# Attention's instruction order from a build-time planner, with paced maximum steps

### What is the reference?

```python
q = einsum('bse,hed->bhsd', x, Wq)           # 16 heads of 16; k and v likewise
scores = einsum('bhsd,bhtd->bhst', q, k) / sqrt(16)
scores = where(tril(ones(s, s)), scores, -inf)
attn = softmax(scores, axis=-1)
out = einsum('bhst,bhtd->bhsd', attn, v)
```

### What was edited?

`attention_order` becomes a greedy planner. It keeps a modelled time for TensorE, ScalarE and VectorE, lists the steps that may come next with the time when each is ready, and takes the one with the shortest wait, by rank among equals. It serves the first, the two middle and the last turn. The max steps have a target for each unit, as before but without rounding, met within a few steps on either side. "copy" now stands right behind the block's last value group, and "lift", "turn" and the value group wherever the plan puts them. The instructions and their number stay.

```diff
--- before.py
+++ after.py
@@ -515,55 +515,172 @@
     return with_lifts(max_stream()[:lead])
 
 
+def score_width(q, u):
+    return 512 - max(u - 4 * q, 0) * P
+def max_width(step):
+    _, b, q, qt, pair, ch = step
+    return (qt + 1) * P if ch == q else 512
+HANDOVER = 0.1
+PE_COST = {"score": 0.01, "mask": 0.06, "lift": 0.25, "turn": 0.5}
+DVE_COST = {"max": 0.15, "lift": 0.43, "negate": 0.3, "place": 1.04, "turn": 0.78, "add": 0.68}
+class Plan:
+    def __init__(self, first, final):
+        self.blocks, self.order = attention_blocks(), []
+        self.units = [(b, q, u) for b, q in self.blocks for u in range(4 * (q + 1))]
+        lead, stream = FIRST_LEAD if first else LEAD, max_stream()
+        self.stream = with_lifts(stream[lead:] + ([] if final else stream[:LEAD]))
+        self.targets = self.step_targets(first)
+        self.extra = NORM_AHEAD if final else {}
+        self.pe = self.act = self.dve = self.cut = self.copied = self.row_free = 0.0
+        self.exp, self.value, self.slot, self.placed = [], [], [0.0, 0.0], {}
+        self.made, self.turns = 0, []
+        through = 0
+        for b, q in self.blocks:
+            through += 8 * (q + 1)
+            if through <= lead:
+                self.placed[b, q] = 0.0
+    def choices(self):
+        out, s, v, n = [], len(self.exp), len(self.value), len(self.units)
+        if s < GRP * n:
+            x, h = divmod(s, GRP)
+            block = self.units[x][:2]
+            if v >= x - 1 and block in self.placed:
+                free = self.exp[s - 3] if s >= 3 else 0.0
+                out.append(("score", max(free, self.placed[block]) + HANDOVER))
+        if v < n and s >= GRP * (v + 1):
+            ready = self.exp[GRP * v + 3]
+            out.append(("value", max(ready, self.copied if self.units[v][2] == 0 else 0.0) + HANDOVER))
+        if self.turns:
+            out.append(("turn", max(self.slot[-2], self.copied) + HANDOVER))
+        if self.stream:
+            kind = self.stream[0][0]
+            if kind == "lift":
+                out.append(("lift", max(self.slot[-2], self.cut) + HANDOVER))
+            elif self.made - self.due() < 6 or s == GRP * n or not out:
+                out.append(("max", self.slot[-2] + HANDOVER))
+        return out
+    def step_targets(self, first):
+        per_batch = len(self.units) // BATCH
+        last_block = per_batch - 4 * QBLK
+        early = 2 * per_batch + 4 - LEAD
+        ramp = ((0, 0), (4, 17), (12, 41), (24, 73))
+        out = []
+        for x in range(len(self.units)):
+            y = x % per_batch + 1
+            if y <= last_block:
+                target = early * y / last_block
+            else:
+                target = early + (2 * per_batch - early) * (y - last_block) / (per_batch - last_block)
+            target += (x // per_batch) * 2 * per_batch
+            if first:
+                target += LEAD - FIRST_LEAD
+                for (x0, m0), (x1, m1) in zip(ramp, ramp[1:]):
+                    if x0 <= x < x1:
+                        target = min(target, m0 + (m1 - m0) * (x + 1 - x0) / (x1 - x0))
+            out.append(target)
+        return out
+    def due(self):
+        x, h = divmod(len(self.exp), GRP)
+        x = min(x, len(self.units) - 1)
+        before = self.targets[x - 1] if x else 0.0
+        return before + (self.targets[x] - before) * h / GRP
+    def rank(self, choice):
+        kind, ready = choice
+        wait = round(max(ready - self.pe, 0.0) / 0.2)
+        if kind == "score":
+            return wait, 0.0 if self.act < self.pe else 3.0
+        if kind in ("max", "lift"):
+            ahead = self.made - self.due()
+            return wait, (1.0 if self.dve - self.pe < 1.0 else 4.0) + (1.5 if ahead > 4 else -1.5 if ahead < -4 else 0.0)
+        return wait, 1.2 if kind == "turn" else 2.0
+    def score(self):
+        x, h = divmod(len(self.exp), GRP)
+        b, q, u = self.units[x]
+        width = score_width(q, u)
+        self.pe += width / 2400 + PE_COST["score"] + (PE_COST["mask"] if u >= 4 * q else 0.0)
+        begin = max(self.act, self.pe + HANDOVER, self.value[x - 2] + HANDOVER if x >= 2 and h == 0 else 0.0)
+        self.act = begin + 0.12 + width * 0.00077
+        self.exp.append(self.act)
+        self.order.append(("score", b, q, u, h))
+        if h == GRP - 1:
+            self.order += self.extra.get(x, [])
+    def products(self):
+        v = len(self.value)
+        b, q, u = self.units[v]
+        self.pe += score_width(q, u) / 512
+        self.value.append(self.pe)
+        self.order.append(("value", b, q, u))
+        if u == 4 * q + 3:
+            self.order.append(("copy", b, q))
+            self.act = self.copied = max(self.act, self.pe + HANDOVER) + 0.55
+            self.turns.append((b, q))
+    def slot_step(self, kind):
+        step = ("turn",) + self.turns.pop(0) if kind == "turn" else self.stream.pop(0)
+        self.order.append(step)
+        if kind == "max":
+            width = max_width(step)
+            self.pe += 2 * (width / 2400 + 0.005) + (2 * PE_COST["mask"] if step[5] == step[2] else 0.0)
+            self.dve = max(self.dve, self.pe + HANDOVER) + DVE_COST["max"] + 2 * width * 0.00105
+            self.made += 1
+        else:
+            self.pe += PE_COST[kind]
+            self.dve = max(self.dve, self.pe + HANDOVER, self.row_free if kind == "lift" else 0.0) + DVE_COST[kind]
+        self.slot.append(self.dve)
+        if kind == "turn":
+            self.order.append(("add",) + step[1:])
+            self.dve += DVE_COST["add"]
+    def no_slot(self):
+        while self.stream and self.stream[0][0] in ("negate", "place"):
+            step = self.stream.pop(0)
+            self.order.append(step)
+            self.dve += DVE_COST[step[0]]
+            if step[0] == "negate":
+                self.cut = self.dve + 1.1
+            else:
+                self.row_free = self.placed[step[1:3]] = self.dve
+    def run(self):
+        self.no_slot()
+        while len(self.value) < len(self.units) or self.stream or self.turns:
+            kind, ready = min(self.choices(), key=self.rank)
+            self.pe = max(self.pe, ready)
+            if kind == "score":
+                self.score()
+            elif kind == "value":
+                self.products()
+            else:
+                self.slot_step(kind)
+            self.no_slot()
+        return self.order
 def attention_order(first, final):
 
 
 
-    stream = max_stream()
-    stream = with_lifts(stream[FIRST_LEAD if first else LEAD:] + ([] if final else stream[:LEAD]))
-    tiles = [(b, q, u) for b, q in attention_blocks() for u in range(4 * (q + 1))]
-    per_batch = len(tiles) // BATCH
-    last_block = per_batch - 4 * QBLK
-    early = 2 * per_batch + 4 - LEAD
-    order = []
-    at = made = 0
-    for x, (b, q, u) in enumerate(tiles):
-        y = x % per_batch + 1
-        if y <= last_block:
-            target = early * y // last_block
-        else:
-            target = early + (2 * per_batch - early) * (y - last_block) // (per_batch - last_block)
-        target += (x // per_batch) * 2 * per_batch
-        if first:
-            late = LEAD - FIRST_LEAD
-            target += late
-            ramp = ((0, 0), (4, 17), (12, 41), (24, 73))
-            for (x0, m0), (x1, m1) in zip(ramp, ramp[1:]):
-                if x0 <= x < x1:
-                    target = min(target, m0 + (m1 - m0) * (x + 1 - x0) // (x1 - x0))
-        mine = []
-        while at < len(stream) and (made < target or stream[at][0] != "max"):
-            mine.append(stream[at])
-            made += stream[at][0] == "max"
-            at += 1
-        cut = 1
-        before = 2 if mine else 3
-        order += [("score", b, q, u, h) for h in range(before)] + mine[:cut]
-        if x:
-            order.append(("value",) + tiles[x - 1])
-        order += [("score", b, q, u, h) for h in range(before, GRP)]
-        if x and tiles[x - 1][:2] != tiles[x][:2]:
-            order.append(("copy",) + tiles[x - 1][:2])
-        turn = x > 1 and tiles[x - 2][:2] != tiles[x - 1][:2]
-        if turn:
-            order.append(("turn",) + tiles[x - 2][:2])
-        order += mine[cut:]
-        if turn:
-            order.append(("add",) + tiles[x - 2][:2])
-        if final and x in NORM_AHEAD:
-            order += NORM_AHEAD[x]
-    order += [("value",) + tiles[-1], ("copy",) + tiles[-1][:2], ("turn",) + tiles[-1][:2], ("add",) + tiles[-1][:2]]
-    return order
+    return Plan(first, final).run()
 
 
 def phase_attention(nc, env, qk_parts, max_rows, following, win_t, wout_t, taps_t):
```

### Where does the old version spend its time?

How to read it: one execution, slowest core, us unless ns; L and a number is a source line. 1 busy time by engine, 2 the same in 40 slices (tenths; PEclk the granted TensorE clock), 3 DMA queues, 4 the chain that set the end, 5 groups by cost and what they waited for, 6 DMA issues and landing times. The chain is left out here.

```text
span 1930.1 us, 32190 instructions
## 1 busy us (share of the span) xinstructions
PE 1792.5 (93%) x11318; PEld 1087.1 (56%) x11318; DVE 1140.8 (59%) x1428; ACT 977.0 (51%) x1894; POOL 776.9 (40%) x1086
## 2 busy tenths in 40 slices
PE   6878999999999999999999775999999999999996
PEld 5733333333333333333333464888888888888885
DVE  5578778787877868778787465333333333333336
ACT  6614566666666666566666771333333333333334
POOL 5643325354343544434443631333333333333324
PEclk9979999999999999999999996999999999999998
DMA  6656256383563825639233472226244562536343
GB/s 199 206 118 123 77 123 146 98 165 107 107 153 88 183 90 111 142 88 179 95 102 102 178 287 76 67 69 205 69 141 136 201 205 69 186 84 201 90 111 93
DMA packets 115010, 254.32 MB, mean 132 GB/s; under 512 B 13454, under 2 KB 64532, under 8 KB 110740
## 3 DMA queue, kind: packets, MB, share of 16 engines
q1 hardware_dynamic: 92140, 205.70, 37.9%
q0 software_dynamic: 22720, 46.58, 10.0%
HBM read 167.17 MB, written 85.07 MB: 131 GB/s over the span
## 5 line engine op out<-in xcount | busy, mean ns | idle before, releaser
L834 ACT ACTIVATE at_probs<-at_ps_s 128x512 f32<-128x512 f32 (+3 forms) x1280 | 595.9, 536 | 378.7 <-PE at_ps_s L779 216.0
L859 DVE TENSOR_REDUCE at_mx<-at_ps_m 128x2 f32<-128x1024 f32 (+3 forms) x640 | 658.8, 1062 | 151.0 <-PE at_ps_m L735 84.9
L1427 PE MATMUL mx_ps_xz<-w_buf,mx_h_hi 128*128 x1420 | 454.4, 401 | 2.6 <-DVE mx_h_lo L1563 2.6
L779 PE MATMUL at_ps_s<-at_q,at_k 108*128 108x512 bf16 (+3 forms) x1280 | 372.9, 359 | 24.9 <-DVE at_q L877 15.3
L735 PE MATMUL at_ps_m<-at_k,at_q 96*128 96x512 bf16 (+3 forms) x1280 | 364.0, 357 | 22.9 <-DVE at_mx L859 15.2
L797 PE MATMUL at_ps_o<-at_probs,at_v 128*32 128x512 f32 (+3 forms) x2560 | 305.6, 550 | 3.4 <-ACT at_o_t L842 1.2
L779 PEld LDWEIGHTS at_ps_s<-at_q,at_k 108*128 108x128 bf16 x1280 | 107.8, 98 | 352.8 <-ACT at_probs L834 241.3
L1427 PEld LDWEIGHTS mx_ps_xz<-w_buf,mx_h_hi 128*128 128x128 f32 x1420 | 258.1, 189 | 55.5 <-issue 3.2
L1427 PE MATMUL mx_ps_xz<-w_buf,mx_h_lo 128*128 x710 | 283.1, 399 | 0.0
L1582 DVE TENSOR_TENSOR mx_a_lo<-mx_ps_ho,mx_a_hi 128x512 fp32r<-128x512 f32 x71 | 49.1, 692 | 316.7 <-ACT mx_a_hi L1544 316.7
L735 PEld LDWEIGHTS at_ps_m<-at_k,at_q 96*128 96x128 bf16 x1280 | 115.6, 100 | 129.4 <-DVE at_mx L859 40.7
(11 more groups left out here) (207 smaller groups left out, 2373.5 us busy)
## 6 DMA issues: line engine op xcount, KB each, us to landing
wexp<-ex_out SPq DMA_DIRECT2D x96, 512.0 KB, 2.9
w_buf<-wexp SPq DMA_DIRECT2D x32, 1536.0 KB, 12.7
ex_raw<-win_t SPq DMA_DIRECT2D x80, 256.0 KB, 7.3
ex_taps<-taps_t SPq DMA_DIRECT2D x64, 256.0 KB, 5.3
qk_parts<-pj_part SPq DMA_DIRECT2D x32, 384.0 KB, 3.0
at_q<-qk_parts SPq DMA_DIRECT2D x42, 256.0 KB, 9.9
at_k<-qk_parts SPq DMA_DIRECT2D x42, 256.0 KB, 10.3
sb_res<-x SPq DMA_DIRECT2D x8, 512.0 KB, 7.3
```

Source lines behind the costliest of these rows:

```text
L779: ins = pe.matmul(ps_s[:, s % S_BANKS, 0:width], kb[b][0:S_ROWS, h, u * P:(u + 1) * P], qb[b][0:S_ROWS, h, q0:q0 + width], start=True, sto ...
L834: act.activation(probs[:, unit % 2, h, 0:width], ps_s[:, s % S_BANKS, 0:width], ACT.Exp, scale=SCORE_SCALE).then_inc(exped, 1)
L859: dve.tensor_reduce(mx[:, q % 2, qt, 2 * pair:2 * pair + 2, ch], ps_m[:, slot, :, 0:width], AX.X, ALU.max).then_inc(slot_read, 1)
L1427: ins = pe.matmul(out, a[:, h[0], h[1]], z, start=first and k == 0, stop=last and k == 2)
```

### What were the times without the change?

| | before |
|---|---|
| median of 3 runs | 1934.08 us (1930.55 to 1934.96) |
| profiled execution: its own time / span | 1932.13 us / 1930.1 us |
| granted clock of TensorE, mean | 0.968 |
| PE (matmul) busy | 1792.5 us, 93% |
| DVE (VectorE) busy | 1140.8 us, 59% |
| ACT (ScalarE) busy | 977.0 us, 51% |
| POOL (GpSimd) busy | 776.9 us, 40% |

### What did the forecast say?

The fixed order of matmul groups, not a full engine, was taken to set attention's pace: 956 us, 838 of it TensorE's work, some 118 slack. Recovering a third, 38 us, from 1934 us gave 1896 us, range 1862 to 1933.

### What happened to the run time?

The edit saved 1.3% of the run time.

| | before | after |
|---|---|---|
| median (4 runs each, one chip) | 1932.32 us (1930.51 to 1934.96) | 1906.97 us (1904.97 to 1910.77) |
| profiled execution: its own time / span | 1932.13 / 1930.1 us | 1907.39 / 1905.4 us |
| granted clock of TensorE, mean | 0.968 | 0.973 |

The ratio is 0.9867, with a 95% interval of 0.9853 to 0.988: 25.4 us off. The instructions are the same, and the four turns now take 258.6, 232.2, 231.2 and 218.7 us (between first value groups) in place of 263.3, 237.5, 238.9 and 222.4, 21.5 us less together. The first of these value groups starts 2.5 us earlier as well (122.7 us of the span in place of 125.2).

A forecast was written before the change was run, and what follows sets the result against it.

The forecast's parts named there:

- The work on TensorE: In attention, score, maximum, value, mask, lift and turn work sums to 105 us per turn and batch, 838 us, unchanged by the planner.
- The slack: Of the attention's 956 us, some 118 us is not TensorE's work.
- Where the slack lies: Most of the 118 us was placed in diagonal units, 16 of 40; a full unit was called nearly dense, 2.88 of 2.96 us.
- VectorE and ScalarE as no floor: Before the change, VectorE idles 41.6 of 270 us before the reductions and ScalarE 97.3, so the fixed pattern sets the pace.
- A third of the slack, 38 us: Issuing other ready matmuls in attention while some wait was to recover a third of the 118 us, 38 us.
- The pace: The planner lets maxima run a few steps ahead in full units of attention; no size of its own.
- The way to the other side: Too short hand-overs put unready matmuls at TensorE's queue head: 0.1 us per unit, 32 us, 1966 us; chance of slower 0.17.

### Why was the prediction nearly right?

**The main cause.** The kernel became 25.4 us faster (ratio 0.9867) because the planner's order makes TensorE wait less: for placed queries (16.9 to 3.1 us), for maximum slots (32.5 to 15.1) and for lifts (7.5 to 4.8), with less time lost at 1.2 GHz (19.2 to 13.6), at the price of 20.4 us of new waits at value groups and turns. It gets there by placing steps of all kinds together in TensorE's in-order queue. No single placement that was tried carries the gain. With only the maxima moved two steps earlier in the old pattern the kernel took 5.1 us less: the waits for placed queries and the clock gave 26.5 us, and other waits took back 23.2. With only the output copy and its turn moved earlier it took 2.1 us less, which is within the noise. With the planner's number of maxima for each unit but the old pattern inside the unit it took 1944.0 us, 12 us more than before and 37 us more than the planner's own order. The other way round, one kind of step put at a wrong place in the planner's order lost all: late placing of the queries of the last block, 1932.1 us; a late copy, 1941.9 us. The late copy also pushed turns up against it, so that run doesn't price one step alone. Which share of those 37 us belongs to maxima, scores or value groups was not separated further, and the old pattern with several such edits together, without the planner's share, was not run: how much of the gain a few edits by hand would reach stays open.

**The work on TensorE, foreseen at 838 us for attention.** Right: the matmuls' columns, summed over the trace with the time that each takes at full clock and 0.09 us at both ends of a value group, give 839.6 us, the same before and after (the prediction's own terms, 105 us times eight, are 840). The stretch was read a little short: 956 us from 136 us on, where the value groups run from 125.2 to 1088 us, 963 us. The slack was foreseen at 118 us; from 129 us of the span on, it measured 129.9 us before, some 14 of it time of the value groups themselves and no wait.

**Where the slack lies, foreseen in the diagonal units.** This step failed. The prediction took one full unit, of 2.96 us with 2.88 us of work, for typical and so left some 15 us of slack to the 192 full units (0.08 us each) and the rest to the 128 diagonal ones. Of the 129.9 us of waits before, 96 us stood in the full ones and 34 us in the diagonal ones, if whatever follows a unit's fourth score is booked to the next unit. If a wait is booked to the unit whose value group starts next, it is some 62 us in the full ones and 71 in the diagonal ones, as the largest waits stand where a diagonal unit hands over to a full one. Either way a full unit is far from dense. Seven times of eight the queries of a batch's last query block came 1.8 us late at its first score (16.9 us of waits in all for placed queries), the clock fell around five of these waits, and maximum steps waited for a slot. Where the gain lies can't be told from such a booking: by the first one the full units went from 96 to 72 us and the diagonal ones from 34 to 37, by the second the full ones from 62 to 71 and the diagonal ones from 71 to 41. The plan did take maximum columns from diagonal units (from 1616 to 1472 a unit in the middle turns, by the first booking) and give them to full ones, but nearly that share by itself, in the old pattern, made the kernel slower.

**VectorE and ScalarE as no floor.** Right: both idled less and did the same work; VectorE's idle time before its reductions fell from 151.0 to 123.9 us and ScalarE's from 378.7 to 329.6 us.

**A third of the slack, 38 us.** The mechanism was right, the size was not: 25.4 us, a fifth of the 118. The third was a guess with no row behind it, and the range was wide enough for the difference. The term left out was what comes back. 39.5 us of waits went away (placed queries 13.8, maximum slots 17.4, lifts 2.7, stretches at 1.2 GHz 5.6), and 20.4 us of new ones came at value groups (5.2 to 20.6) and at turns (3.7 to 8.7). The prediction took no more than a third in part because the plan would price a full value group at 0.85 us against 1.00 in the trace. That misread the diff: the plan has width / 512, which is 1.00 us for a full one. It is short only for narrow ones (0.75, 0.50 and 0.25 us, where the trace has 0.785, 0.571 and 0.358 to the next start). Giving the plan 1.05 us and a hand-over of 0.2 in place of 0.1 nearly halved the waits at value groups, but the kernel took 1913.4 us, no faster: the waits moved to maximum slots (15.1 to 25.8) and the clock dropped more (13.6 to 23.1 us).

**The clock, not in the sum.** In the old order the granted clock fell to 1.2 GHz for 44 us of the attention (from 129 us of the span on), for 27 of them around five of the seven waits of 1.8 us for the last query block's queries; after the change, for 24 us in all. The Trainium skill, "TensorE: Matmul & The Clock Gate", section "A second HAM failure mode: psum-queue depth-cycling", tells of a bf16 kernel in which TensorE idles briefly and often between matmul groups and goes back and forth between half and full rate. The trace agrees only in part: with the maxima two steps earlier the waits summed to as much (128.2 us against 129.9), yet with none above 1.6 us no drop was left between 200 and 1080 us. Short waits were not always harmless either: in the changed kernel two of the drops stand at waits of 0.9 us, for the output copy at the end of a turn.

**The pace.** The prediction gave the pacing a part ("a few steps ahead in full units"). With it taken out, the kernel took 1909.8 us, within the spread of the changed kernel (1905.0 to 1910.8), and its full units in the middle turns got as many maximum columns. So maxima do run ahead in full units, but it is the modelled readiness of steps that puts them there.

**The way to the other side**, steps not ready at the head of the queue, priced at 32 us, was real but smaller than the gain: those are the 20.4 us of new waits of value groups and turns, against 39.5 us that went.

### What carries over to other kernels?

Where one engine takes steps of several kinds in order, judge an order by its waits kind by kind: an edit that ends one wait and keeps a rigid pattern moves it to the next kind (26.5 us won and 23.2 us given back here). Look first for a rare long wait, such as 1.8 us at the start of a block, since it can take the clock down with it; and before trusting a unit as typical, sum the distance between starts over all units. A planner with rough costs is worth having even so, but its order hangs together: both steps that were moved by hand behind it here, a late place and a late copy, lost the whole gain.

### What did the runs show of the hardware?

- In the kernel before, TensorE waited 1.8 us seven times for the queries of a last query block, behind some 5 us of mostly narrow matmuls (128 to 384 columns). Around five of these waits the granted clock fell to 1.2 GHz, around two (at 339 and 933 us) it did not. At 1.2 GHz a 512-column score started 0.40 to 0.43 us after the last in place of 0.22. With eight such waits put back in the planner's order, seven of them 2.0 to 2.8 us, the clock fell at six; the waits cost 14.3 us and the stretches at 1.2 GHz 10.3 us more.
- A value group (four fp32 matmuls in tiles of 32 columns) costs time at both ends, worked out from start times: a maximum matmul of 512 columns is followed by a value group after 0.306 us and by another bf16 matmul after 0.215, and the second half of a value group by a bf16 matmul after 0.525 us where the first half takes 0.433. That is 0.09 us twice for each of 320 value groups, 58 us that no order of this kind takes away. Whether the change between bf16 and fp32 costs it or the tiles was not separated. The turns are fp32 too, without such tiles, and show nothing of the kind: one starts 0.215 us after a 512-column score, and the next bf16 matmul 0.108 us after its last, as far as its own matmuls stand apart.
